# Expert tiles in two batches: images 0 to 2 first, the last image alone second

**Profiler page.** How to read it: one execution, slowest core, us unless ns; L and a number is a source line. 1 busy time by engine, 2 the same in 40 slices (tenths; PEclk the granted TensorE clock), 3 DMA queues, 4 the chain that set the end, 5 groups by cost and what they waited for, 6 DMA issues and landing times.

```text
span 836.6 us, 17744 instructions
## 1 busy us (share of the span) xinstructions
PE 667.5 (80%) x5228; PEld 501.0 (60%) x5229; DVE 514.4 (61%) x1719; ACT 418.2 (50%) x1238; POOL 239.3 (29%) x406
## 2 busy tenths in 40 slices
PE   3998899986889989698998957687641599999953
PEld 2784486654558556355755633553430499999953
DVE  4209378938857884875797567679763144444434
ACT  2227634653742554554256455325311388887842
POOL 3100042001013730201472010246015355555540
PEclk9999999997999999689999979957965699999985
DMA  8100000001000000000000070011022122221236
GB/s 316 57 1 26 1 6 1 2 1 51 1 2 6 27 27 1 26 1 2 5 30 23 26 203 0 4 35 45 2 76 61 45 64 68 65 70 60 66 115 234
DMA packets 34288, 38.63 MB, mean 46 GB/s; under 512 B 11668, under 2 KB 27044, under 8 KB 33956
## 3 DMA queue, kind: packets, MB, share of 16 engines
q1 hardware_dynamic: 28660, 26.77, 10.4%
q0 software_dynamic: 4416, 9.00, 3.0%
q10 hardware_dynamic: 1152, 2.10, 0.7%
HBM read 24.94 MB, written 13.98 MB: 47 GB/s over the span
## 4 chain that ended last, share of the span: by engine, by line
PE 53%; DVE 24%; issue 6%; ACT 6%; POOL 5%; DMA 4%; SPq 2%; DVEq 0%; POOLq 0%; ACTq 0%
PE ps L1919 7%; PE ps L1903 7%; PE ps L1483 6%; PE ps L1488 6%; PE ps L1537 5%; PE ps L1594 4%; DVE nmx L1060 4%; PE ps L1621 3%; DVE t_tok L1186 3%; DVE x_tok L1045 3%; PE ps L1552 3%; DVE r_P L1070 3%; PE ps L1524 2%; POOL xs_d L651 2%; PE ps L1651 2%
## 5 line engine op out<-in xcount | busy, mean ns | idle before, releaser
L783 ACT ACTIVATE r_P<-ps,nmx 128x225 f32<-128x225 f32 (+1 forms) x192 | 85.8, 467 | 58.4 <-DVE nmx L1060 58.4
L946 ACT ACTIVATE R<-ps,R 128x128 f32<-128x128 f32 x292 | 83.2, 368 | 43.9 <-PE ps L1903 43.9
L687 POOL DMA_INDIRECT z_d<-R x72 | 69.4, 964 | 65.6 <-DVE R L1445 47.3
L1483 PE MATMUL ps<-ident,r_P 128*128 128x128 f32 (+1 forms) x384 | 58.8, 291 | 32.5 <-ACT R L796 14.6
L574 POOL TENSOR_TENSOR rstd<-vpe,minus_half 128x8 f32<-128x8 f32 x8 | 13.3, 1659 | 236.7 <-DVE vpe L1006 236.7
L1483 PEld LDWEIGHTS ps<-ident,r_P 128*128 128x128 f32 (+1 forms) x384 | 47.0, 155 | 56.0 <-issue 28.9
L1060 DVE TENSOR_REDUCE nmx<-ps 128x4 f32<-128x900 f32 (+1 forms) x64 | 73.3, 1153 | 10.6 <-PE ps L1594 10.4
L1919 PE MATMUL ps<-w_sb,R 128*128 x576 | 79.6, 281 | 0.0
L1903 PE MATMUL ps<-R 128*128 128x128 f32 x584 | 78.9, 279 | 0.0
L1903 PEld LDWEIGHTS ps<-R 128*128 128x128 f32 x584 | 72.4, 195 | 0.0
L651 POOL DMA_INDIRECT xs_d<-pay,pos x64 | 62.9, 982 | 32.6 <-issue 18.9
(11 more groups left out here) (225 smaller groups left out, 1337.1 us busy)
## 6 DMA issues: line engine op xcount, KB each, us to landing
R<-xs_d SPq DMA_DIRECT2D x76, 65.0 KB, 1.8
x_sb<-x SPq DMA_DIRECT2D x4, 512.0 KB, 3.4
w_sb<-w1k SPq DMA_DIRECT2D x1, 2048.0 KB, 8.7
w_sb<-w1v SPq DMA_DIRECT2D x1, 2048.0 KB, 13.3
w_sb<-fw SPq DMA_DIRECT2D x1, 2048.0 KB, 9.5
w_sb<-fw SPq DMA_DIRECT2D x4, 512.0 KB, 10.2
out<-x_tok ACTq DMA_DIRECT2D x8, 256.0 KB, 2.3
t_d<-t_tok SPq DMA_DIRECT2D x3, 512.0 KB, 2.6
```

The source lines that it names most:

```text
L687: gp.indirect_dma_start(z_d, bass.IndirectOffsetOnAxis(wd[:, r, 1:2].bitcast(U32), 0), yrow[:, r, :], None).then_inc(y_out[r], 16)
L783: last = sc.activation(Pb[t % NRING][:, h, 0:m], bank(name)[:, (h % 2) * m:(h % 2) * m + m], ACT.Exp, bias=nmx[:, t % NRING, h:h + 1], acc ...
L946: last = sc.activation(hT[:, r % 2, c, :], hid(r)[:, C * c:C * c + C], ACT.Gelu, bias=wx[:, r, O_B1 + c:O_B1 + c + 1])
L1483: last = tr(bank(name)[0:m, k * j:k * j + k], src, ident[0:k, 0:k])
```

**Starting point.**

| | before |
|---|---|
| time, median of 3 runs | 843.75 us (840.40 to 846.77) |
| the profiled execution's own time | 838.55 us |
| its span | 836.6 us |
| PE busy | 667.5 us, 80% of the span |
| DVE busy | 514.4 us, 61% |
| ACT busy | 418.2 us, 50% |
| POOL busy | 239.3 us, 29% |
| mean granted clock of TensorE | 0.904 |

**Computes.**

```python
x = x + conv(ln_c(x))              # compressed, selected and window attention, gated
t = to_tokens(x)                   # 4 x 1024 tokens of 128 channels
t = t + ffn(ln_t(t))
...
def ffn(x):                        # N = 4096 tokens, D = 128, H = 512, E = 8
    logits = xt @ Wr + br
    probs = softmax(logits)
    top_p, top_idx = top_k(probs, 2)
    weights = top_p / top_p.sum(-1)
    xn = (xt - mu) * rsqrt(var + eps)
    xe = xn[None] * ln_g[:, None] + ln_b[:, None]
    h = gelu(einsum('end,edh->enh', xe, W1) + b1)
    y = einsum('enh,ehd->end', h, W2) + b2
    return (weights[:, :, None] * sel).sum(1)     # sel: the two chosen experts' y
```

**Modification.** The expert stage is split into two batches with regions, counts and a table of their own: images 0 to 2 (48 full tiles and up to 8 partial ones, 56) and image 3 (16 and 8, 24), 80 tiles in all where there were 72. The table of the first batch is built during the last image's compressed attention, and its tiles begin in the last steps of that image's selected attention, then run between the pieces of its seam, router and table. The results of images 0 to 2 are formed between tiles of the second batch; that of image 3 after them. The loops of four tiles are written out as 83 steps. The first-layer weights of each tile come from DRAM by a DMA of 265 KB (128 x 518 fp32) into a ring of 4, instead of ACT's copy from SBUF; the ring of rows is 8 deep instead of 4, and GpSimd's small copy of weight and destination is gone. The core of the diff, in the order SP, POOL, ACT, DVE, PE:

```diff
-CAP = B * N + 128
-NTILE = 2 * B * N // 128 + E
...
+SPLIT = 3
+BATCH = [list(range(SPLIT)), list(range(SPLIT, B))]
+CAP = [len(g) * N + 128 for g in BATCH]
+NTILE = [2 * len(g) * N // 128 + E for g in BATCH]
+NPAD = E
+REGION = [E * c + NPAD * 128 for c in CAP]
...
+Y_LAG, H_LAG = 3, 1
+XRING, WRING = 8, 4
+NSTEP = NALL + Y_LAG
...
+STEP_SEL, STEP_OS, STEP_TT, STEP_RT, STEP_RK, STEP_TAB = 0, 3, 13, 14, 18, 22
...
+def out_step(b):
+    return NTILE[0] + 12 + b * ((NTILE[1] - 8) // SPLIT)
...
+            def tail_pads(q):
+                sp.wait_ge(tail_ready, q + 1)
+                for e in range(E):
+                    row = sp.value_load(tail_i[0:1, q, e:e + 1], min_val=0, max_val=sum(REGION) - 128)
+                    p0 = ((E + NPAD) * q + e) * 128
+                    sp.dma_start(xs_d[bass.ds(row, 128), :], pad_d[p0:p0 + 128, :]).then_inc(pad_in, 16)
+                sp.wait_ge(pad_in, 16 * (2 + E * (q + 1)))
+                sp.wait_ge(scattered, 16 * 2 * NT * (BATCH[q][-1] + 1))
+                sp.wait_ge(*copied(f"tb{q}"))
+            def load_rows(n):
+                k = n % XRING
+                if n >= XRING:
+                    sp.wait_ge(*row_stored(n - XRING))
+                row = sp.value_load(tab_i[0:1, 1, n:n + 1], min_val=0, max_val=sum(REGION) - 128)
                 sp.dma_start(xrow[:, k, :], xs_d[bass.ds(row, 128), :]).then_inc(xrow_in[k], 16)
 
-            for k in range(4):
-                load_rows(0, k)
-            with sp.Fori(1, NTAB // 4) as i:
-                for k in range(4):
-                    sp.wait_ge(tr_full, 4 * i + k - 3)
-                    sp.wait_ge(wd_ready, 4 * i + k - 3)
-                    load_rows(i, k)
-            for k in range(4):
-                sp.wait_ge(xrow_in[k], 16 * (NTAB // 4))
-                sp.wait_ge(y_out[k], 16 * (NTILE // 4))
-            for b in range(B):
+            def load_weights(n):
+                k = n % WRING
+                if n >= WRING:
+                    sp.wait_ge(*copied(f"fh{n - WRING + H_LAG}"))
+                e = sp.value_load(tab_i[0:1, 0, n:n + 1], min_val=0, max_val=E - 1)
+                sp.dma_start(wx[:, k, :], fwx[bass.ds(e, 1), :, :].rearrange("a p n -> p (a n)")).then_inc(wx_in[k], 16)
+            def load_sums(b):
+                q = 0 if b < SPLIT else 1
+                for n in range(NTILE[0] + q * NTILE[1] - XRING, NTILE[0] + q * NTILE[1]):
+                    sp.wait_ge(*row_stored(n))
                 if b >= 2:
 
-                    sp.wait_ge(res_full, 2 * b - 2)
+                    sp.wait_ge(*filled(f"out1@{b - 2}"))
                 for j in range(2):
                     sp.dma_start(zz[b % 2][j], z_d[(j * B + b) * N:(j * B + b + 1) * N, :].rearrange("(p t) c -> p (t c)", p=128))\
                       .then_inc(zz_in[b % 2], 16)
+            tail_pads(0)
+            for n in range(NALL):
+                if n == NTILE[0]:
+                    tail_pads(1)
+                load_rows(n)
+                load_weights(n)
+                if n == STEP_OS + WRING + 2:
+                    sp.wait_ge(*filled(f"Os1@{B - 1}"))
+                    sp.wait_ge(t_stored, 16 * (B - 1))
+                    for b in range(B - 1):
+                        sp.dma_start(t_all[b], t_d[b, :, :]).then_inc(t_in, 16)
+                for b in BATCH[0]:
+                    if n == out_step(b) - 4:
+                        load_sums(b)
+            for b in BATCH[1]:
+                load_sums(b)
...
+            def expert_step(k):
+                n = k - Y_LAG
+                if not 0 <= n < NALL:
+                    return
+                pool.wait_ge(y_ready, n + 1)
+                pool.nop(nofuse=True)
+                gp.indirect_dma_start(z_d, bass.IndirectOffsetOnAxis(xrow[:, n % XRING, C + 1:C + 2].bitcast(U32), 0),
+                                      yrow[:, n % XRING, :], None).then_inc(y_out[n % XRING], 16)
...
+            for k in range(STEP_OS + 7):
+                expert_step(k)
+            second_inverse_root(2 * B - 1, B - 1)
+            for k in range(STEP_OS + 7, STEP_RK + 1):
+                expert_step(k)
+            for k in range(STEP_RK + 1, NSTEP):
+                i = k - STEP_RK - 1
+                if i < 2 * NT:
+                    scatter_row(B - 1, i // NT, i % NT)
+                expert_step(k)
...
+            def expert_step(k):
+                n = k - H_LAG
+                if not 0 <= n < NALL:
+                    return
+                act.wait_ge(*filled(f"fh{k}"))
+                if n >= 2:
+                    act.wait_ge(*filled(f"fx{n - 2 + Y_LAG}"))
+                for c in range(HC):
+                    last = sc.activation(hT[:, n % 2, c, :], bank(f"fh{k}")[:, C * c:C * c + C], ACT.Gelu,
+                                         bias=wx[:, n % WRING, O_B1 + c:O_B1 + c + 1])
+                last.then_inc(read_sem(f"fh{k}"), 1)
...
-            def expert_weights(i, n):
-                e = act.value_load(tab_i[0:1, 0, bass.ds(4 * i + n, 1)], min_val=0, max_val=E - 1)
-                sc.activation(wx[:, n % 4, :], fw_sb[:, bass.ds(e, 1), 0:W1X].rearrange("p a n -> p (a n)"), ACT.Copy)\
-                  .then_inc(wx_ready, 1)
...
+                    if b == SPLIT:
+                        if t == TAB_SLOT:
+                            tails_and_tiles(0)
+                        if t == TAB_SLOT + 2:
+                            tiles_up_to(0)
+                        if t == TAB_SLOT + 4:
+                            table_columns(0)
+                        if t == TAB_SLOT + 7:
+                            table_rows(0)
+                    if t >= NT and b + 1 == B:
+                        expert_step(STEP_SEL + t - NT)
...
+            def expert_step(k):
+                name, n = f"fx{k}", k - Y_LAG
+                dve.wait_ge(*filled(name))
+                if 0 <= n < NALL:
+                    if n == 0:
+                        dve.wait_ge(table_in, 16)
+                    e = dve.value_load(tab_i[0:1, 0, n:n + 1], min_val=0, max_val=E - 1)
+                    last = ve.tensor_tensor(yb[:, n % 2, :], bank(name)[:, 0:C], b2_all[:, bass.ds(e * C, C)], ALU.add)
+                if k < NALL:
+                    dve.wait_ge(*weights_loaded(k))
+                    if k >= 2:
+                        dve.wait_ge(*filled(f"fh{k - 2 + H_LAG}"))
+                    last = ve.tensor_scalar(xe[:, k % 2, :], bank(name)[:, C:2 * C], wx[:, k % WRING, O_G:O_G + 1],
+                                            wx[:, k % WRING, O_LB:O_LB + 1], ALU.mult, ALU.add)
+                last.then_inc(read_sem(name), 1)
+                if 0 <= n < NALL:
+                    if n >= XRING:
+                        dve.wait_ge(*row_stored(n - XRING))
+                    dve.wait_ge(*copied(name))
+                    ve.tensor_scalar(yrow[:, n % XRING, :], yb[:, n % 2, :], xrow[:, n % XRING, C:C + 1], None, ALU.mult)\
+                      .then_inc(y_ready, 1)
...
+            def last_seam_and_experts(b):
+                branch_output(b, "s", 1, osT)
+                expert_step(STEP_OS)
+                for q in range(4):
+                    combine(b, q)
+                    expert_step(STEP_OS + 1 + q)
+                k = STEP_OS + 5
+                for t in range(4, NT):
+                    dve.wait_ge(*copied(f"pj{t}@{b}"))
+                row_sums(t_tok)
+                expert_step(k)
+                row_variances(EPS_T)
+                expert_step(k + 1)
+                expert_step(k + 2)
+                dve.wait_ge(*filled(f"tt1@{b - 1}"))
+                normalised(2 * b + 1, t_tok, xt_tok, xt_ready)
+                expert_step(k + 3)
+                payload(b)
+                for k in range(k + 4, NSTEP):
+                    if k == STEP_RT:
+                        router_logits(b)
+                        router_maxima(b)
+                    if k == STEP_RT + 1:
+                        router_choices(b)
+                    if k == STEP_RT + 2:
+                        router_counts(b)
+                    if k == STEP_RK:
+                        ranks(b)
+                        rows_of_picks(b)
+                    if k == STEP_RK + 1:
+                        tails_and_tiles(1)
+                    if k == STEP_RK + 2:
+                        tiles_up_to(1)
+                    if k == STEP_RK + 3:
+                        table_columns(1)
+                    if k == STEP_TAB + 1:
+                        table_rows(1)
+                    expert_step(k)
+                    for i in BATCH[0]:
+                        if k == out_step(i):
+                            result(i)
+                for i in BATCH[1]:
+                    result(i)
...
+            def expert_step(k):
+                n = k - Y_LAG
+                name = f"fx{k}"
+                claim(name)
+                if k < NALL:
+                    pe.wait_ge(*row_loaded(k))
```

(150 more changed lines are left out.)

404 lines of the change are left out of this document (186 added, 218 removed).

**Forecast.** PE was taken to bound the tile loop. From 604 us on, the terms summed to 214 us plus 6 for the later start, 220 against 232.6, saving about 12 us: 831 us, range 811 to 849.

**Effect.** Run time went up by 2.8%.

The changed kernel takes 865.03 us (median of 10 runs, 861.36 to 870.71) against 840.36 us for the kernel before in the same session (10 runs, 837.74 to 846.77): a ratio of 1.028, 95% interval 1.0247 to 1.0313. It is slower by about 24 us, where 12 us less were forecast. The profiled execution took 857.91 us, with a span of 856.1 us; it is faster than all ten timed ones, so it shows about 19 of the 24 us.

What follows compares the result with a forecast made beforehand.

Steps and rivals of the forecast that it cites:

- The tiles, 80 at 2.0 us: Expert tile loop from 604 us on: 80 tiles at PE's pace of 2.0 us each, 160 us.
- The term of 13 us for steps paced by DVE, GpSimd and the pads: Expert steps: DVE, POOL and the second batch's pads pace some, each step holding a second 1 us scatter; 13 us.
- The results of images 0 to 2, 10 us: Three results inside the second batch's steps: PE waits for DVE's sums of 1.29 us a pair, about 10 us.
- PE's own seam work, 11 us: Last image's seam: PE's own work there, such as the branch matmuls, about 11 us.
- the last image's result, 20 us: After the tiles: the last image's load, sums, transposes and store, about 20 us, with a shorter z_d load.
- the later start, 6 us: Last image's attention: building the first table and starting the first steps costs DVE about 6 us more.
- The rival that was named: Tile loop: 265 KB weights per tile, ring of four, pace 2.3 us, giving 856 us; chance 0.15 for slower by over 1%.

**Why the prediction was wrong.**

The forecast was 831 us (811 to 849), 12 us faster: PE's idle seam would be filled with tiles of the first three images, three of four results hidden, and 8 more tiles paid. Measured were 865.03 us, a ratio of 1.028.

**The main cause.** The stage of expert tiles no longer runs at PE's pace. SP's one in-order stream of DMA issues, and behind it a ring of rows too short for the time that a row's place is taken, hold it back. Three edits were tried together: SP's weight loads freed of the register read (each tile then gets the first-layer weights of an expert fixed when the kernel is built, in place of its own), the eight pad stores of the second batch issued from ScalarE's queue, and the ring at 10 places instead of 8. The time fell from 865.03 to 842.55 us, a ratio to the kernel before of 1.0013 (0.9972 to 1.0054): as much as the whole loss. Of the 247.3 us from the turn of tile 3 (PE's transpose of that tile's rows) to the end, 22.7 went: 11.6 between tiles 55 and 56, 7.1 in tiles 25 to 55, 3.5 in tiles 56 to 64, and little elsewhere. The pads alone were 9.4 us, the register read alone 6.7, and the ring 7.1 on top of these two. Each of these comes from one profiled execution and is uncertain by a few us; the ratios, 1.028, 1.015 with the pads moved, 1.0111 with both and 1.0013 with all three, bear out the order.

**The tiles, 80 at 2.0 us: wrong in what paces them.** Unhindered steps took 1.89 us, a little less than the 2.0 of the loop before, so PE's part was 9 us too high and not too low. But the forecast gave SP's issues no term. Each issue with an address from the table takes SP 1.1 us and a tile now needs two, 2.2 us; between 676 and 748 us SP waited only 4.9 us in all. Behind this stands the ring of rows: with the register read and the pads out of the way SP waited 23.1 us in the same window, 20.0 of it for the stores of tiles eight earlier. In tiles 37 to 49 of the changed kernel the load of a tile was issued 5.2 us after the store of the tile eight earlier, the turn came 2.9 us after the load, and the tile's own store 11.4 us after the turn. These add up to eight steps of 2.4 us whatever sets the pace; that the ring is a limit is shown by the run with 10 places. The 11.4 us hold three steps' lag, so a slower step feeds itself. The Trainium skill, in "DMA: Bandwidth & Descriptors", section "Anatomy of one DMA — SWDGE (gpsimd) path", says that semaphore waits of a DMA happen on the issuing sequencer before dispatch. The trace agrees: SP issued nothing until the last pad store had landed, 2.27 us after its issue, and with the eight issues ahead of it the load of tile 56's rows stood back from 747.09 to 759.25, 12.2 us.

**The term of 13 us for steps paced by DVE, GpSimd and the pads: mis-sized.** It measured 45 us: 11.4 for router and table steps, 17.5 for tiles 25 to 55, 11.6 for the pads and 4.5 for tiles 56 to 64. The 11.4 stayed much the same in every experiment (12 steps took 32.3 to 34.1 us), so they belong to DVE's router work between tiles and not to the loads; that was argued from the trace and not tried by itself. GpSimd's second scatter, which the forecast named, is in the 17.5: it held the stores of tiles 21 to 31 to one every 2.52 us. With 10 places in the ring of rows and the other two edits that pace of the stores remained, while the steps of tiles 25 to 37 fell from 2.54 to 2.20 us. The 4.5 us hold a cost that the forecast did not have: after PE's long stop at the pads the granted clock was 0.50, and the first step took 4.17 us. An estimate from the trace after puts SP's issues at some 27 us (0.2 us over 80 tiles and 11 for the pads), most of what this term missed.

**The results of images 0 to 2, 10 us: mis-sized.** Steps 64 to 79 took 23.2 us more than 15 undisturbed ones. At each of three results PE stood for DVE's sums and then did the transposes, 4.1 to 4.7 us, 13.3 in all; this is what the forecast had priced. The other 9.9 us it had not: the next rows waited behind z_d's loads on the DMA engines. The load of the rows of tile 65, issued behind them, landed after 5.46 us instead of 2.4, and from 787.2 to 792 us the granted clock was again 0.50. The split of these 23 us was read from the trace; no run took the results out.

**PE's own seam work, 11 us, the last image's result, 20 us, and the later start, 6 us: about right.** Tiles 3 to 13 took 11.8 us over their tiles, but about 3 of them were a wait for rows behind the three loads of t_d (5.28 us to landing), so PE's own work was nearer 9. From the last second-layer matmuls to the end came 17.0 us. The branch outputs began at 610.93 us, 6.9 later than before. That is one execution: the profiles of the edited kernels reached tile 3 2.3 to 10.1 us later than this one.

**The rival that was named: right in direction, mostly wrong in mechanism.** It put a slower outcome at 856 us through the bytes of the weight stream and its ring of four places. With 3 KB instead of 259 KB per tile the time was still 861.33 us and the ratio 1.0235, so the bytes are not the bulk of it, though they lengthen other transfers and so the way round the ring of rows. In the stretch of tiles the ring of four was no limit of the changed kernel: between 676 and 748 us SP waited 0.3 us for a free place in it. It seems to have become one when the rest was relieved, with 20.8 us of such waits in the same window of the kernel with all three edits.

**What stays open.** The timed runs of the changed kernel lie 3.5 to 13 us above its profiled one, while the kernel before is within 2 us at its median. So some 5 us of the 24 are not in the trace that was read here. In the profiles of the edited kernels the stretch ahead of tile 3 ended between 608.8 and 618.9 us. The latest had a granted clock of 0.76 between 500 and 550 us where the earliest had 0.90; but three others that also had 0.90 there ended at 613.9 to 615.4, so this does not account for it, and the cause was not found. Even the best variant is level with the kernel before, not faster: the filled seam gives back no more than 8 extra tiles, the router steps and the results take. What a kernel with more places for the weights, or without PE's register read between the turn and the second layer, would do was not tried.

**What to carry to other kernels.**

When a transfer is moved into a queue that already serves a loop, count that queue's issues per iteration at the spacing that the trace shows between them, register reads included, and compare it with the pace of the bounding engine. For every ring, add up the way round (wait for the store, issue, load, lag in steps, store) and divide by the number of places: a ring fit for the old pace and latency may bound the new one. Such a sum taken from the slow kernel always gives the slow pace; what tells the limits apart is what the issuing queue waits for, and that moved here from almost nothing to the stores and then to the weights as each limit was lifted. One-off work in the same in-order stream (pads, loads for a later stage) stalls all that stands behind it; issue it early or from a queue with room.

**What the runs showed of the hardware.**

A DMA issue of SP with an address from a register came every 1.1 us (1.3 us for the pad stores), one with a fixed address about 0.4 us after its forerunner. GpSimd's indirect DMAs of a tile's rows came no closer than 1.26 us (0.96 busy and 0.30 between). Beside a weight stream of 259 KB per tile a 65 KB load took 2.4 us and a 64 KB scatter to DRAM 3.6 us, at a DMA share of 0.60; with 3 KB per tile they took 1.8 and 2.3 us. With 259 KB but SP's issues closer together the scatter took 2.8 us. From 755 to 761 us PE had no work and the granted clock was 0.50, the lower of its two levels (1.2 GHz); it was still 0.50 from 761 to 764, where eight second-layer matmuls took 2.07 us that take 0.89 at 1.00, the upper level (2.4 GHz). The same came after PE had stood idle for 3.87 us before the turn of tile 65. The Trainium skill, in "DMA: Bandwidth & Descriptors", section "Anatomy of one DMA — SWDGE (gpsimd) path", lays most of a DMA's fixed time of about 2 us on the wait for the written data's receipt, not on its issue. The 2.3 us of the scatter beside 3 KB weight loads fit that size, while how the time is made up no run here shows.
